# Layer 2 of a four-layer convolution kernel: convolutions as sixteen 32x32 products, bands laid out by the host, variance and inverse on column quarters

**Trace summary.** One profiled execution on the slowest core, in us unless ns is written; L12 is line 12 of the kernel. 1 busy time (PEld: TensorE's weight loads), 2 busy tenths in 40 slices (PEclk: granted clock), 3 DMA queues, 4 the chain that ended last, 5 costly groups with the idle time before them and its releaser, 6 DMA issues. The chain is left out here.

```text
span 873.8 us, 18355 instructions
## 1 busy us (share of the span) xinstructions
PE 696.0 (80%) x8078; PEld 306.2 (35%) x8078; DVE 587.6 (67%) x507; ACT 384.7 (44%) x407; POOL 273.9 (31%) x151
## 2 busy tenths in 40 slices
PE   4677768965688898898896673999986997994986
PEld 3365446630112222122222242444464225431332
DVE  5786874635889889889996735643352363649885
ACT  0545651313768778787873314221102310597000
POOL 1321331327867877877772602000000000000000
PEclk8679998987899999999999786999998977997989
DMA  4000000497888998998881332000004022000112
GB/s 161 1 2 3 3 2 4 140 257 194 218 216 208 221 224 218 222 224 213 204 207 57 44 39 62 1 0 1 0 0 96 1 84 109 0 0 0 54 43 96
DMA packets 42570, 83.68 MB, mean 96 GB/s; under 512 B 23035, under 2 KB 26582, under 8 KB 42143
## 3 DMA queue, kind: packets, MB, share of 16 engines
q1 hardware_dynamic: 40002, 76.58, 35.3%
q0 software_dynamic: 2112, 4.98, 1.9%
q10 hardware_dynamic: 384, 1.05, 0.6%
HBM read 66.07 MB, written 12.32 MB: 90 GB/s over the span
## 5 line engine op out<-in xcount | busy, mean ns | idle before, releaser
L654 POOL TENSOR_SCALAR l_ramp<-l_ramp 128x1024 f32<-128x1024 f32 x64 | 178.9, 2799 | 65.4 <-ACT l_ramp L811 65.4
L908 DVE SCALAR_TENSOR_TENSOR l_prod<-l_ramp,psum 128x2048 f32<-128x2048 f32 x64 | 146.3, 2286 | 26.4 <-PE psum L738 14.7
L1095 PE MATMUL psum<-l2a_context,l2a_tz 128*128 128x496 f32 (+3 forms) x240 | 101.5, 586 | 15.2 <-DVE l2a_tz L1036 15.2
L738 PE MATMUL psum<-l_ramp,l_xs 32*32 32x512 f32 x2048 | 76.4, 619 | 31.3 <-DVE l_prod L908 25.9
L824 ACT ACTIVATE l_ramp<-l_ramp,l_shift 128x1536 f32<-128x1536 f32 x64 | 100.3, 1568 | 0.0
L900 DVE TENSOR_SCALAR l_ramp<-psum 128x1024 f32<-128x1024 f32 x64 | 78.0, 1218 | 8.5 <-PE psum L709 8.5
L811 ACT ACTIVATE l_ramp<-psum 128x1024 f32<-128x1024 f32 x64 | 65.5, 1024 | 37.8 <-PE psum L717 37.8
L1095 PEld LDWEIGHTS psum<-l2a_context,l2a_tz 128*128 128x128 f32 x240 | 46.3, 193 | 69.8 <-issue 54.4
L749 PE MATMUL psum<-l_prod,l_rsum 128*32 128x512 f32 x512 | 67.7, 605 | 1.5 <-DVE l_prod L908 1.5
L1517 POOL MEMSET l_half_one<- 128x1 f32 x1 | 0.1, 100 | 186.1 <-POOLq L975 186.1
L1140 ACT ACTIVATE l2a_context<-psum 128x512 f32<-128x512 f32 x24 | 14.3, 597 | 83.9 <-PE psum L1095 83.9
(11 more groups left out here) (230 smaller groups left out, 1094.9 us busy)
## 6 DMA issues: line engine op xcount, KB each, us to landing
l_ramp<-l_rows SPq DMA_DIRECT2D x256, 192.0 KB, 4.3
l_c<-l_terms SPq DMA_DIRECT2D x8, 480.0 KB, 6.4
l_terms<-l_split SPq DMA_DIRECT2D x16, 192.0 KB, 5.2
x<-in_x_dram SPq DMA_DIRECT2D x4, 512.0 KB, 6.6
l_images<-l_ramp POOLq DMA_DIRECT2D x16, 128.0 KB, 3.7
l_rows<-l_prod SPq DMA_DIRECT2D x16, 128.0 KB, 6.2
l_xw<-l_images POOLq DMA_DIRECT2D x4, 512.0 KB, 4.8
l_xr<-x SPq DMA_DIRECT2D x16, 128.0 KB, 2.8
```

Of the source, the lines that this page charges most:

```text
L654: nc.gpsimd.tensor_scalar(both, both, 1.0, None, ALU.min).then_inc(s["clipped_singles"], 1)
L738: mm = pe.matmul(sums_ps[C * j:C * j + C, i, :], xs[C * i:C * i + C, g % 2, q, Q * sel + j, :], ramp1[C * i:C * i + C, n % (AHEAD + 1), j, ...
L908: dve.scalar_tensor_tensor(prod[:, n // Q % 2, n % Q].rearrange("p i n -> p (i n)"), ramp0[:, n % RING, :], 1.0, sums_ps.rearrange("p i n ...
L1095: mm = pe.matmul(out[:, :, lo:hi], tz[:, cg, ROWS[l] + reach + d, :, :], context[:, l % 2, cg, :, lo + d:hi + d], start=(d == 0), stop=(d ...
```

**Timings so far.**

| What | Value |
|---|---|
| Time, median of 3 runs | 872.71 us |
| The profiled execution: time, span | 875.76 us, 873.8 us |
| Busy in the span: PE, DVE, ACT, POOL | 80%, 67%, 44%, 31% |
| Last addition of layer 1 ends | 475.04 us |
| First convolution of layer 2 starts, last addition to `acc` ends | 542.52 us, 658.61 us |
| First transfer to channels lets a matmul start | 668.85 us |
| 670 to 696 us (units up to the last variance): PE busy, granted clock | 24.18 of 26 us, 0.87 |
| 696 to 726 us (inverse and projection): PE busy, granted clock | 28.41 of 30 us, 0.72 |
| Last addition of layer 2 ends, layer 3's first statistics start | 721.00 us, 726.63 us |
| 726 us to the end (layer 3): PE busy, DVE busy | 114.57 of 148 us, 106.21 us |

**Task.**

```python
y = jnp.einsum('bhwc,cd->bhwd', x, Wf) + bf
q = y[..., :C]
ctx = y[..., C:2 * C]
gates = y[..., 2 * C:]
ctx_all = jnp.zeros_like(ctx)
for l, k in enumerate((k0, k1, k2)):          # depthwise, 3x3, 5x5, 7x7
    ctx = gelu(dwconv_same(ctx, k))
    ctx_all = ctx_all + ctx * gates[..., l:l + 1]
ctx_global = gelu(jnp.mean(ctx, axis=(1, 2), keepdims=True))
ctx_all = ctx_all + ctx_global * gates[..., FOCAL_LEVEL:]
modulator = jnp.einsum('bhwc,cd->bhwd', ctx_all, Wh) + bh
x_out = q * modulator
mu = jnp.mean(x_out, axis=-1, keepdims=True)
var = jnp.mean(jnp.square(x_out - mu), axis=-1, keepdims=True)
x_out = (x_out - mu) * jax.lax.rsqrt(var + LN_EPS) * gamma + beta
x_out = jnp.einsum('bhwc,cd->bhwd', x_out, Wp) + bp
```

**Patch.** Statistics of the groups for layer 2 are taken at the end of layer 1, and its first weights are loaded during layer 0. All four groups are normalised and projected in straight code, with `xn` holding all of them. The host lays out the bands, which three DMAs load; `tz` and its copies are gone. A convolution is sixteen 32x32 products for each row d and half of the channels, between input quadrant a and output quadrant j; as this exchanges quadrant and slot, the second product is carried over by 16 DMAs into `moved`. Gelu and the products take 128x2048 at a time. In the second block the variance has its columns in quarters on four partition quadrants, the inverse root works on 128x128, and its spreading is 16 small products with one copy for each half. The products with `wh` and `cen` have one PSUM bank each where they had two. Cut to its core:

```diff
+            dve.wait_ge(s["added"], NH * (G - 1))
+            for g in range(G - 1):
+                group_stats(nc, dve, x, g, after[:, g], const["mv"], s["seen_after"], g + 1, s["stats_after"])
+            dve.wait_ge(s["added"], NH * G - 1)
+            nc.vector.bn_stats(after[:, G - 1, 0, :], x[:, G - 1, 0:BANK]).then_inc(s["seen_after"], 1)
             add(TOTAL // (SETS * Q) - 1)
...
+            dve.wait_ge(s["added"], NH * G)
+            nc.vector.bn_stats(after[:, G - 1, 1, :], x[:, G - 1, BANK:N]).then_inc(s["seen_after"], 1)
+            dve.wait_ge(s["seen_after"], G + 1)
+            nc.vector.bn_aggr(const["mv"][:, G - 1, :], after[:, G - 1, :, :]).then_inc(s["stats_after"], 1)
...
-    band = acc[:].rearrange("p b c h -> p (b c h)")[:, 0:CG * TAPS * W].rearrange("p (t w) -> p t w", w=W)
-    tz = sb("tz", [P, CG, TAPS, Q, W])
...
+    bands = [sb(f"band{l}", [P, CG, size, W]) for l, size in enumerate(SIZES)]
+    xn = sb("xn", [P, G, N])
+    even = sb("even", [P, B, CG, H])
+    odd = sb("odd", [P, B, CG, H])
     gates = sb("gates", [P, GATES, B, H])
...
+    gated = sb("gated", [P, B, Q, H])
...
-        for col in range(W):
-            sp.dma_start(band[col:P:W], w["kpad"][:, :, W - 1 - col:2 * W - 1 - col]).then_inc(s["band_loaded"], 16)
+        for l in range(FOCAL):
+            sp.dma_start(bands[l][:], w[f"band{l}"]).then_inc(band_loaded[l], 16)
...
+        sp.wait_ge(s["gated_done"], 2 * HALVES)
+        sp.wait_ge(s["ab_done"], 8)
+        for r in range(Q):
+            for k in range(Q):
+                sp.dma_start(moved[quadrant(k), r:CG:Q, :], turned[quadrant(r), k:CG:Q, :]).then_inc(s["product_moved"], 16)
...
-        nc.gpsimd.memset(tz[:], 0.0).then_inc(s["tz_zeroed"], 1)
...
-        on_diagonal(nc.gpsimd.tensor_copy, 0)
...
+        def convolve(l, half):
+            source, reach = (even, odd)[l % 2], SIZES[l] // 2
+            if l > 0:
+                pe.wait_ge(s["gelu_done"], HALVES * (l - 1) + half + 1)
+            rows = sorted(range(-reach, reach + 1), key=abs)
+            for d in rows:
+                lo, hi = max(0, -d), min(H, H - d)
+                for j in range(Q):
+                    for a in range(Q):
+                        slot = Q * half + j
+                        out = psum[quadrant(j), Q * half + a, :].rearrange("p (b h) -> p b h", h=H)
+                        mm = pe.matmul(out[:, :, lo:hi], bands[l][quadrant(a), slot, reach + d, :],
+                                       source[quadrant(a), :, slot, lo + d:hi + d], start=(d == 0), stop=(d == rows[-1]))
+            mm.then_inc(s["conv_done"], 1)
...
-                if l > 0:
-                    pe.wait_ge(s["gelu_done"], CG * (l - 1) + cg + 1)
-                out = psum[:, cg, :].rearrange("p (b h) -> p b h", h=H)
-                rows = sorted(range(-reach, reach + 1), key=abs)
-                for d in rows:
-                    lo, hi = max(0, -d), min(H, H - d)
-                    mm = pe.matmul(out[:, :, lo:hi], tz[:, cg, ROWS[l] + reach + d, :, :],
-                                   context[:, l % 2, cg, :, lo + d:hi + d], start=(d == 0), stop=(d == rows[-1]))
-                mm.then_inc(s["conv_done"], 1)
...
+            for half in range(HALVES):
+                convolve(l, half)
+                if l == FOCAL - 1:
+                    pe.wait_ge(s["hsum_done"], half + 1)
+                    pe.matmul(psum[:, Q * half, 0:Q * B], const["blocks"][:],
+                              hsum[:, half].rearrange("p b c -> p (b c)"),
+                              start=True, stop=True).then_inc(s["total_done"], 1)
+        keep_warm(pe, psum[:, 1, :], const, 6)
...
+        def gelu(l, half):
+            act.wait_ge(s["conv_done"], HALVES * l + half + 1)
+            if l == 2:
+                act.wait_ge(s["gated_done"], half + 1)
+            slots = slice(Q * half, Q * half + Q)
+            act.activation((odd, even)[l % 2][:, :, slots].rearrange("p b c h -> p c b h"),
+                           psum[:, slots, :].rearrange("p c (b h) -> p c b h", h=H), ACT.Gelu).then_inc(s["gelu_done"], 1)
...
+        for l in range(FOCAL - 1):
+            for half in range(HALVES):
+                gelu(l, half)
...
+        for half in range(HALVES):
+            gelu(FOCAL - 1, half)
+            gelu_mean(half)
+    @block.gpsimd
+    def _(pool):
+        pool.wait_ge(s["global_done"], 2)
+        pool.wait_ge(s["product_moved"], 16 * Q * Q)
+        nc.gpsimd.tensor_tensor(spare, gate(FOCAL), ctx_g[:, 1].unsqueeze(3).broadcast_to([P, B, Q, H]),
+                                ALU.mult).then_inc(s["gated3_done"], 1)
...
+        def first_product(half):
+            dve.wait_ge(s["gelu_done"], half + 1)
+            dve.wait_ge(s["ctx0_read"], NJ * G)
+            dve.tensor_tensor(four(acc, half), four(odd, half), gate(0), ALU.mult).then_inc(s["gated_done"], 1)
+        def second_product(half):
+            dve.wait_ge(s["gelu_done"], HALVES + half + 1)
+            dve.wait_ge(s["ctx0_done"], NJ * G)
+            dve.tensor_tensor(gathered(turned, half), four(even, half), gate(1), ALU.mult).then_inc(s["gated_done"], 1)
+        def third_product(half):
+            dve.wait_ge(s["gelu_done"], 2 * HALVES + half + 1)
+            if half > 0:
+                dve.wait_ge(s["added3"], 1)
+            dve.tensor_tensor(gated[:], four(odd, half), gate(2), ALU.mult).then_inc(s["gated_done"], 1)
+        def sum_rows(half):
+            dve.wait_ge(s["gelu_done"], 2 * HALVES + half + 1)
+            dve.tensor_reduce(hsum[:, half], four(odd, half), AX.X, ALU.add).then_inc(s["hsum_done"], 1)
...
+            dve.tensor_scalar(xn[:, g, :], x[:, g, :], const["mv"][:, g, 0:1], const["rstd"][:, g:g + 1],
+                              ALU.subtract, ALU.mult).then_inc(s["xn_ready"], 1)
+        dve.wait_ge(const["later_loaded"], const["later_count"])
+        take_context(0)
+        take_context(1)
...
+        first_product(0)
...
+        first_product(1)
+        second_product(0)
...
+        second_product(1)
...
+        sum_rows(0)
+        third_product(0)
+        add(0, gated[:], lambda: dve.wait_ge(s["gated_done"], 5))
+        for half in range(HALVES):
+            add(half, gathered(moved, half), lambda: dve.wait_ge(s["product_moved"], 16 * Q * Q))
         dve.wait_ge(s["global_done"], 1)
...
+        dve.wait_ge(s["added"], count[0])
+        dve.tensor_tensor(gated[:], gate(FOCAL), ctx_g[:, 0].unsqueeze(3).broadcast_to([P, B, Q, H]),
+                          ALU.mult).then_inc(s["a2_done"], 1)
+        dve.wait_ge(s["a2_done"], 2)
+        dve.tensor_tensor(four(acc, 0), four(acc, 0), gated[:], ALU.add).then_inc(s["added3"], 1)
+        sum_rows(1)
+        third_product(1)
+        add(1, gated[:], lambda: dve.wait_ge(s["gated_done"], 6))
+        add(1, spare, lambda: dve.wait_ge(s["gated3_done"], 1))
...
+    MOD, CEN, VAR, OUT = 0, 1, 2, 4
...
         def modulate(u):
             half, g = divmod(u, G)
-            if u >= 2:
-                pe.wait_ge(s["xo_done"], u - 1)
+            if u >= 1:
+                pe.wait_ge(s["xo_done"], u)
...
         def variance(u):
             half, g = divmod(u, G)
             pe.wait_ge(s["sq_done"], u + 1)
-            pe.matmul(psum[0:B, 4 + half, :], avg[:, g, :], sq[:, u % 2, :], start=(g == 0), stop=(g == G - 1))\
-              .then_inc(s["var_done"], 1)
+            for k in range(Q):
+                mm = pe.matmul(psum[C * k:C * k + C, VAR + half, 0:QUART], avg[:, g, :],
+                               sq[:, u % 2, QUART * k:QUART * (k + 1)], start=(g == 0), stop=(g == G - 1))
+            mm.then_inc(s["var_done"], 1)
+        def invert(half):
+            bank = OUT if half == 0 else 0
+            pe.wait_ge(s["rstd_done"], half + 1)
+            for g in range(G):
+                for k in range(Q):
+                    mm = pe.matmul(psum[:, bank + k, QUART * g:QUART * (g + 1)], spread[C * k:C * k + C, g, :],
+                                   rstd[C * k:C * k + C, half, :], start=True, stop=True)
+            mm.then_inc(s["inv_done"], 1)
         def project(n):
-            half, g = divmod(n, G)
-            pe.wait_ge(s["rstd_done"], half + 1)
-            if n >= DEEP:
-                pe.wait_ge(s["inv_copied"], n - DEEP + 1)
-            pe.matmul(psum[:, n % DEEP, :], spread[:, g, :], rstd[:, half, :], start=True, stop=True).then_inc(s["inv_done"], 1)
-            if n >= DEEP:
-                pe.wait_ge(s["scaled"], n - DEEP + 1)
-            if n == DEEP - 1:
-                pe.wait_ge(s["std_done"], NH)
-            pe.matmul(psum[:, late(n), :], w2[:], xo[:, half * G + g, :], start=True, stop=True).then_inc(s["out_done"], 1)
...
+            if n == 0:
+                pe.wait_ge(s["inv_copied"], 1)
+            if n >= G:
+                pe.wait_ge(s["scaled"], n - G + 1)
+            pe.matmul(psum[:, OUT + n % G, :], w2[:], xo[:, n, :], start=True, stop=True).then_inc(s["out_done"], 1)
```

(141 more changed lines are left out.)

266 lines of the change are left out of this document (86 added, 180 removed).

**Outcome.** The edit saved 10.3% of the run time.

The changed kernel takes 783.15 us (median of 4 runs, 782.71 to 785.04) against 872.94 us (872.16 to 875.23) of the kernel before on the same chip: a ratio of 0.8972, 95% interval 0.8949 to 0.8994. That is 89.8 us less, where the forecast had 103.

The account below looks back on a forecast made before the run. Layer 2's stretches were taken as bound by TensorE's remaining work, then VectorE, then units and VectorE's pairs. Savings of 32, 53 and 18 us, other layers unchanged, made 873 less 103, or 770 us, range 754 to 790.

Parts of the forecast that it names:

- thirty sets: Layer 2's second stretch: thirty sets of sixteen 32x32 products side by side take 34 us, from layer 1's 1.15 us each.
- The rival: Layer 2's convolutions: 32x32 products sharing a row quadrant don't run side by side; about 1,120 us; chance of slower 0.02.
- the first stretch of layer 2: From layer 1's end to the first convolution: band waits and copies go, TensorE's work stays; 35 us, saving 32.
- The second stretch: Layer 2's convolutions to the last addition to `acc`: bound moves from TensorE to VectorE; 63 us instead of 116, saving 53.
- fourteen passes of 2.4 us: Layer 2's second stretch: VectorE's passes over 128x2048, at about 2.4 us each by the 0.69 us for a quarter.
- 12 us of filter scaling: Layer 2's second stretch: filter scaling counted in VectorE's time, 12 us.
- The stall on the sixteen transfers: Layer 2's second stretch: VectorE stalls perhaps 8 us on the sixteen transfers of the second product.
- four groups of about 5.5 us: Layer 2's first stretch: TensorE's work per group, 3.05 us for small products and some 2 us for q.
- The third stretch: Layer 2's end, first arrival to last addition: spreading becomes small products side by side; 34 us instead of 52, saving 18.
- The later units: Layer 2's third stretch: the units fall from 2.9 to about 2.2 us.
- the eight pairs: End of layer 2's third stretch: set by VectorE's eight pairs of 1.45 us.

**Why the prediction was right in kind and 13 us too low.**

**The main cause** of the 89.8 us is the form of the convolutions' products. Block diagonal 128x128 products gave way to sixteen 32x32 ones that run side by side: 32.4 us of TensorE where it had been 101.5. With the 128x128 form alone put back and all else of the change kept (its weights are other columns of the same tables, so its values differ), the stretch from the first convolution to the last addition to `acc` went from 57.9 to 121.7 us. That kernel took 846.0 us (one run, on another chip, where the kernel before took 873.9); the changed kernel takes 783.2. The forecast took the price from layer 1, where a set of sixteen costs 1.15 us; thirty sets made 34 us, and 1.08 us a set was measured. The Trainium skill (TensorEngine Tiling (Array Packing), Key Properties) says that different tiles can load weights and multiply in parallel; the 1.08 us for sixteen, against 0.85 us for one 128x128 product, agrees.

The rival, in which products that share a row quadrant run one after the other, didn't happen. It was priced at some 1,120 us, as if all sixteen ran singly. With only the four of a quadrant in turn a set would take about 3.4 us, an estimate from 0.85 us for one 128x128 product; thirty sets would need as much of TensorE as the old form, with which the kernel took 846.0 us. The measured 1.08 us rules out both.

Against the forecast, the first stretch of layer 2 (to the first convolution) came out 15 us longer, the second (to the last addition to `acc`) 5 us shorter and the third (to layer 2's last addition to x) 5 us longer. The layers around took 2.7 us less, for which nothing was forecast and nothing here shows a cause. So the 13 us are a sum of misses of both signs.

**The second stretch** was forecast at 63 us and took 57.9. VectorE bounds it, as forecast: from its first product on it stands still for 2.6 us in 52. The forecast named fourteen passes of 2.4 us, two row sums, 12 us of filter scaling and a stall of 8 us; these make 58 us, and the other 5 had no name. The trace has thirteen passes of 2.29 us on VectorE (the fourteenth is GpSimd's), the same row sums and scaling, and 5.9 us before the first pass. The stall on the sixteen transfers was wrong: they were issued in 10.4 us and landed 2.4 us after issue, the last at about 558.9 us, and the addition that needs them began at 559.63 us, right behind other work. The margin is only 0.7 us.

Not foreseen was that VectorE's addition beside GpSimd's product takes 5.61 us in place of 2.29. With the product on VectorE the addition took 2.29 us and the stretch was 1.2 us shorter. The Trainium skill (SBUF — State Buffer, "SBUF: two separate sides") calls the port pair of the two an exclusive lock, held for a whole instruction, and counts a VectorE operation with two SBUF inputs among those that contend for it with a GpSimd operation that reads SBUF. The trace agrees: GpSimd's product ended at 576.93 us, and the addition, due from 573.48, ended 2.16 us later, while the VectorE product that had begun before GpSimd's kept its 2.28 us. VectorE was slowed beside GpSimd in the kernel before as well: two normalisings, each of which reads one tensor, took 13.65 us beside a GpSimd memset, the next two 1.53. That memset went with the change; no run tests it alone.

**The step that failed** is "four groups of about 5.5 us" in the first stretch, which was forecast at 35 us and took 50.1. The groups took 35.4 us in place of 22. The price had been read from the last group of the kernel before, which ran in the second round of a loop. The change writes the four groups out, and each then pauses for its code: 4.44, 2.24, 1.76 and 2.17 us, 10.6 together. With groups two to four in a loop the second and third round had no pause, and the three took 19.0 us where they had taken 23.7, or 22.2 at full clock throughout. The trace of the kernel before had shown it already: in the first round of its loop the small products paused 1.55 and 1.67 us, in the second not at all. The first pause is long because the code shares the DMA engines with 2 MB of bands: with those loads issued later it was 1.62 us. The Trainium skill (Runtime: NRT & Kernel Launch, Instruction fetch mechanics) says that the crossing of a 16 KiB boundary of code is mostly hidden, and that kernels prefer full unrolling where possible. Here the loading of code was not hidden and the loop was 3.2 us faster, and the measurement decides. Another 3.2 us came from a lowered clock: the products with `wq` took 3.75 and 3.23 us in two groups, 1.9 at full clock.

The start of the stretch hid a second cost. Layer 2 began 3.3 us after GpSimd's last operation, because that engine, given the inverse root at the very end of layer 1's block, had to drain before the block could end. With the root moved into layer 2's block the normalising began 1.73 us after the last statistics in place of 4.30.

**The third stretch** was forecast at 34 us from the first arrival of a transfer and took 38.1. The later units took 2.27 us each (2.2 forecast). But the first two wait for transfers, as before, and the products with `wh` and `cen` behind the second wait took 1.94 and 1.91 us where the later ones take 1.13 and 1.02 (granted clock 0.76 from 595 to 602 us). At the end the last square stands behind the inverse's copy of 1.87 us on ScalarE. So the last variance came 24.3 us after the first arrival, where eight units of 2.2 us are 17.6; VectorE's first pair began 1.2 us later, and the eight pairs with the second inverse between them filled 12.6. Before the first arrival 1.4 us were added: the 32 transposes took 5.44 us where they had taken 3.84, at a granted clock of 0.84 against 1.00. These come from the trace; none was tested alone.

With code loading, its contention, GpSimd's drain and the shared port all eased at once (two pauses of 2.01 and 2.52 us stay) the kernel took 771.9 us, beside the forecast of 770. That the two numbers meet is partly luck, since the third stretch's miss is not among the four and the totals of different chips differ by some microseconds. The two first stretches fell by 9.3 us together, where the four had been expected to give 11. That the host's bands took the wait of 15.2 us away was read from the trace and not tested alone.

**What to carry to other kernels.**

A block diagonal matrix in a 128x128 product spends three quarters of the array on zeros; if the data lie so that every 32x32 tile has work, sixteen products took 1.08 us here where one large product took 0.85. Once that bound is gone, the next one (here VectorE) sets the stretch, so count its passes first. A price read from a loop's later round doesn't hold for the same work written out: hundreds of short products need their code in time, and the code competes with the bulk loads that a kernel likes to issue at the same moment. Look whether the same work paused in the loop's first round. In this kernel GpSimd cost 2.6 us by work in the last moments of a block, and 1.2 us by work beside a VectorE pass that reads two tensors from SBUF.

**What the runs showed of the hardware.**

- Straight code of short products (128x48 columns, 256 records in 2.93 us) paused 1.5 to 2.6 us once per 256 records, and 4.4 us with the DMA engines 92% busy.
- The next block began 3.3 us after the end of a GpSimd operation of 0.58 us that closed a block, and 0.4 us after VectorE's last operation where GpSimd had finished long before.
- A VectorE addition of 2.29 us that met a GpSimd product of 4.61 us took 5.61 us.
- In the projection of the third stretch the granted clock was 1.00, where the old form (16 spreading products of 512 columns between the others) had 0.72 in its last 30 us.
